# The first attention layer: eight batch rows written out instead of looped

## What was changed

On TensorE, ScalarE and GpSimd the loop over rows 0 to 6 and the separate row 7 become one Python loop that writes out eight rows. On VectorE the same is done for rows 1 to 6. With `b` a Python number, every count and address in `row(b)` is a constant.

```diff
--- before.py
+++ after.py
@@ -555,9 +555,8 @@
                     if i > 1:
                         pe.wait_ge(rope_mult, i - 1)
                     project(0, i, SLOT[i])
-                with pe.Fori(0, B - 1) as b:
-                    row(b)
-                row(B - 1, last=True)
+                for b in range(B):
+                    row(b, last=b == B - 1)
 
             @block.scalar
             def _(act):
@@ -655,9 +654,8 @@
                 turn_x(0)
                 for i in range(NT):
                     take_v(0, 0, i, SLOT[i])
-                with act.Fori(0, B - 1) as b:
-                    row(b)
-                row(B - 1, last=True)
+                for b in range(B):
+                    row(b, last=b == B - 1)
 
             @block.vector
             def _(dve):
@@ -787,10 +785,8 @@
                 turn_x(0)
                 for i in range(NT):
                     rope(0, i, SLOT[i])
-                row(0, first=True)
-                with dve.Fori(1, B - 1) as b:
-                    row(b)
-                row(B - 1, last=True)
+                for b in range(B):
+                    row(b, first=b == 0, last=b == B - 1)
                 for i in range(NT):
                     stats(B - 1, i)
                 dve.wait_ge(stats1_done, NT * B + NT)
@@ -850,9 +846,8 @@
                 pool.sem_inc(o_lo_done, 1)
                 for i in range(NT):
                     rotate(0, i)
-                with pool.Fori(0, B - 1) as b:
-                    row(b)
-                row(B - 1, last=True)
+                for b in range(B):
+                    row(b, last=b == B - 1)
```

## What the kernel has to compute

```python
def _L0_attn_ref(x, Wq, Wk, Wv, Wo, bo):      # 16 heads of 64
    q, k, v = (split_heads(x @ W) for W in (Wq, Wk, Wv))
    q, k = apply_rope(q), apply_rope(k)
    sim = jnp.einsum('bid,bjd->bij', q, k) * scale
    sim = jnp.where(causal[None], sim, -jnp.inf)
    attn = jax.nn.softmax(sim, axis=-1)
    out = jnp.einsum('bij,bjd->bid', attn, v)
    return merge_heads(out) @ Wo + bo

def _L0_ffn_ref(x, w_gate, w_up, w_down):     # hidden 768, weights dequantized from integers
    h = jax.nn.silu(x @ wg.T) * (x @ wu.T)
    return h @ wd.T

xn = _layernorm(x)
x = x + _L0_attn_ref(xn, ...) * _silu(_L0_ffn_ref(xn, ...))
```

## The kernel as it stood

| | |
|---|---|
| time, median of 3 | 2100.8 us |
| time of the profiled execution | 2100.51 us |
| its span | 2098.8 us |
| mean granted TensorE clock | 0.977 of full |
| TensorE matmuls busy | 1930.3 us (92%), 12160 instructions |
| VectorE busy | 1442.2 us (69%), 2908 |
| ScalarE busy | 1288.3 us (61%), 3069 |
| GpSimd busy | 666.4 us (32%), 1032 |
| instruction queues q8 and q14 | 1.46 MB and 0.70 MB, 0.3% and 0.1% of 16 engines' span |

### Profiler output for the unedited kernel

One profiled execution on the slowest core, in us unless ns is written; L12 is line 12 of the kernel. 1 busy time (PEld: TensorE's weight loads), 2 busy tenths in 40 slices (PEclk: granted clock), 3 DMA queues, 4 the chain that ended last, 5 costly groups with the idle time before them and its releaser, 6 DMA issues. The chain is left out here.

```text
span 2098.8 us, 39214 instructions
## 1 busy us (share of the span) xinstructions
PE 1930.3 (92%) x12160; PEld 1474.2 (70%) x12160; DVE 1442.2 (69%) x2908; ACT 1288.3 (61%) x3069; POOL 666.4 (32%) x1032
## 2 busy tenths in 40 slices
PE   1999999999999999999999689994999999999997
PEld 1877878777878788788788578883556556656653
DVE  5785885876858858858678554422777777777773
ACT  3675674664656746646566565531686786776774
POOL 0353452543543534525435223332001011011012
PEclk9999999999999999999999889997899999999999
DMA  6110211111111111111111373312000011011001
GB/s 221 41 41 25 49 41 33 40 32 42 42 32 41 42 32 44 39 42 36 26 41 41 118 275 105 103 61 100 4 18 22 30 50 50 0 50 50 0 31 40
DMA packets 72942, 111.82 MB, mean 53 GB/s; under 512 B 5952, under 2 KB 46784, under 8 KB 72256
## 3 DMA queue, kind: packets, MB, share of 16 engines
q1 hardware_dynamic: 72224, 108.62, 17.5%
q10 hardware_dynamic: 544, 1.05, 0.2%
HBM read 55.12 MB, written 20.97 MB: 36 GB/s over the span
## 5 line engine op out<-in xcount | busy, mean ns | idle before, releaser
L1518 DVE TENSOR_REDUCE nm<-ps 128x1 f32<-128x512 f32 x512 | 336.8, 687 | 114.6 <-PE ps L1377 110.8
L1629 ACT ACTIVATE pt<-pst 128x512 f32<-128x512 f32 x512 | 296.0, 602 | 142.4 <-PE pst L1385 141.4
L805 POOL TENSOR_SCALAR pr<-pr,rinv 128x128 f32<-128x128 f32 (+3 forms) x512 | 264.8, 538 | 359.4 <-DVE rinv L691 359.4
L570 ACT ACTIVATE pr<-sc,nmax 128x128 f32<-128x128 f32 (+3 forms) x512 | 266.2, 528 | 141.3 <-DVE nmax L680 139.8
L811 POOL TENSOR_TENSOR qk<-ra,rb 128x256 f32<-128x256 f32 x256 | 183.9, 740 | 243.5 <-DVE rb L702 187.6
L680 DVE TENSOR_REDUCE nmax<-sc 128x1 f32<-128x128 f32 (+3 forms) x512 | 219.9, 483 | 57.8 <-PE sc L405 57.6
L1377 PE MATMUL ps<-kb,qb 96*128 96x512 f32 x512 | 238.2, 467 | 12.6 <-DVE nm L1518 10.0
L1385 PE MATMUL pst<-qb,kb 128*128 128x512 f32 x512 | 208.1, 408 | 6.7 <-ACT pt L1629 3.6
L403 PE MATMUL sc<-k,qs 128*128 128x256 f32 (+2 forms) x512 | 205.4, 403 | 1.3 <-DMA k<-k 1.2
L1377 PEld LDWEIGHTS ps<-kb,qb 96*128 96x128 f32 x512 | 97.7, 191 | 144.2 <-DVE nm L1518 95.6
L417 PE MATMUL w<-ident,pr 128*128 128x128 f32 x1280 | 172.1, 282 | 22.7 <-DVE rb L702 18.1
(11 more groups left out here) (203 smaller groups left out, 4703.5 us busy)
## 6 DMA issues: line engine op xcount, KB each, us to landing
k<-k SPq DMA_DIRECT2D x256, 128.0 KB, 2.2
raw<-in_w SPq DMA_DIRECT2D x16, 704.0 KB, 5.5
raw<-in_w SPq DMA_DIRECT2D x8, 640.0 KB, 5.1
xa<-in_x SPq DMA_DIRECT2D x2, 2048.0 KB, 13.8
x<-in_x SPq DMA_DIRECT2D x8, 512.0 KB, 3.6
x_scratch<-x SPq DMA_DIRECT2D x8, 512.0 KB, 3.4
xt_hi_scratch<-xt_hi SPq DMA_DIRECT2D x1, 4096.0 KB, 13.6
xt_lo_scratch<-xt_lo SPq DMA_DIRECT2D x1, 4096.0 KB, 23.3
```

The costliest lines, as they stand in the source:

```text
L570: act.activation(pr[:, h, SOFF[i]:SOFF[i] + (i + 1) * P], sc[:, bank, at:at + (i + 1) * P], ACT.Exp, bias=nmax[:, h, i:i + 1], accum_out=r ...
L805: pool.tensor_scalar(p, p, rinv[:, h, i:i + 1], 1.0, ALU.mult, ALU.mult).then_inc(scaled, 1)
L1518: dve.tensor_reduce(nm[:, g % 2, i, h:h + 1], ps[:, i % 2, :], AXX, ALU.max, negate=True).then_inc(max_done, 1)
L1629: act.activation(pt[:, g % 2, h, i, :], pst[:, i % 2, :], ACT.Exp).then_inc(exp_done, 1)
```

## Timing with the edit

Change in run time: -1.0%.

| | before | after |
|---|---|---|
| time, median of 4 runs each | 2101.24 us (2099.96 to 2102.17) | 2079.57 us (2079.46 to 2081.89) |
| span of the profiled execution | 2098.8 us | 2077.8 us |
| instructions in the trace | 39214 | 36138 |
| mean granted TensorE clock | 0.977 | 0.980 |

The ratio is 0.9900, with a 95% interval of 0.9883 to 0.9917: 21.7 us less, about twice the 11 us forecast and outside the range of 2086 to 2095 us.

What follows compares the result with a forecast made beforehand. TensorE was taken to bound the kernel, its matmuls busy 138 of every 143 us of a looped row. Removing six turns, 10.5 us (11.0 by matmul distance), with nothing gained inside rows, gave 2090.0 us, range 2086 to 2095.

Steps and rivals of the forecast that it cites:

- TensorE's turn: Between the output projection's last matmul and the next row's first: 1.75 us saved at each of six boundaries, 10.5 us together.
- Inside a row I expect nothing: Within a row: no gain, since looped row 6's waits are for other engines' work and written-out row 7 shows similar ones.
- My check of the sum: Mean looped row of 143.15 us against row 6 running into row 7, 141.40 us: 1.75 us saved per row.
- The other engines' turns: At the row boundary: VectorE's, ScalarE's and GpSimd's turns lie in the same spot, already within the 1.75 us.
- The way to the other side: In seven written-out rows: late-fetched code stalls an engine, 3 us each, giving about 2111 us; slower had chance 0.05.

## Afterwards

### Why the prediction was right in part, and too small

The kernel went from 2101.2 to 2079.6 us. The main cause is the turn of TensorE's hardware loop, 10.9 us between the rows. The forecast had it, and missed two more: register arithmetic for addresses on VectorE, 4.2 us, and fewer stretches of half clock, 4.8 us. So the time fell below the forecast range, whose lower end was 2086 us.

- **TensorE's turn: right, in place and size.** The forecast was 1.75 to 1.84 us for each of six turns, 10.5 to 11.0 us. From the last matmul of the output projection to the first of the next row the traces show 1.68, 1.66, 2.20, 2.11, 2.03 and 1.97 us before and 0.12 us six times after: 10.9 us. With TensorE alone written out the kernel took 2087.6 us where the kernel before took 2099.8, 12.2 us less. With TensorE's loop over pairs of rows in the otherwise written-out kernel, two turns are left and it took 2083.8 us, 4.2 us more than with none. In all these traces TensorE's own branch covers the gap.
- **"Inside a row I expect nothing": the step that failed.** The sum put the inside of a row at nothing. I argued that the waits in a looped row and in the written-out row 7 were about the same, from their totals. They were not, and it was there to be read: at the start of the down projection TensorE waited 0.68 us for VectorE in a looped row, and from the matmul before to the projection's first one it was 1.02 us, against 0.33 us in row 7. VectorE worked out the addresses of four statistics instructions a row in registers, two operations ahead of each, and they held up the in-order stream behind which the down projection waits. That is 6 x 0.69 = 4.2 us. With VectorE alone written out this distance was 0.33 us and the kernel took 2093.3 us, 6.5 less than the kernel before. With VectorE looped and only those addresses made constant (the statistics then are of the wrong rows) it was 0.26 us and the kernel took 2080.9 us, 1.3 us above the full change.
- **My check of the sum came out right for the wrong reason.** Row 6 lasts 141.40 us, and I took the 1.75 us to the other rows' mean of 143.15 as all that a loop costs. But row 6 was itself a looped row: the difference of two looped rows holds only the turn. The row to compare with was a written-out one, which now lasts 139.55 us. That 1.75 also fits the turn so closely is in part luck: the mean went by the start of the loop's head, which in row 0 lies 0.94 us ahead of the first matmul and in row 6 about 0.1 us, and it holds row 0, written out on VectorE, with only 141.19 us. From matmul to matmul the mean is 143.02 us.
- **The granted clock: a term that the sum didn't have.** In the profiled execution before, each of rows 1 to 6 held 3.4 us at half clock, after only two of them. Matmul by matmul against a row at full clock, five of the six cost 1.0 to 1.05 us each and the sixth, at the very start of a row, 1.6 us; the two after cost 1.9 us together. The difference is 4.8 us. The traces bear out the price of one, not why there are fewer. Five were seen with TensorE's six turns and VectorE written out, three with two turns, and three, one, none, three and two in the five traces without a turn of TensorE. Stretches within 0.3 us of a row's start occurred only where TensorE turned (three in two traces); the others start 32.6 to 35.1 us into a row, also without turns, from 0.3 us before to 1.3 us after the end of a wait of TensorE for VectorE of 2.2 to 2.3 us, which every row has. Whether the turn causes some or only shifts the row against them stays open, and so this part of the gain is measured in one execution of each kernel and not explained.
- **The sum.** 10.9 (turns) + 0.6 (the matmul behind each) + 4.2 (down projection) + 4.8 (clock) = 20.5 us, as much as the block's last matmul starts earlier (1185.36 to 1164.83 us). Two shifts of about 0.1 us a row, one lost about 33 us into it and one won back at about 112 us, nearly cancel. Another 0.4 us came behind the block. The medians are 21.7 us apart, but in the later runs the kernel before took 2099.8 and 2099.1 us where it had taken 2101.2, so 1.5 to 2 us of the 21.7 are scatter.
- **The other engines' turns: right.** VectorE's turn takes 2.8 to 3.05 us and stands on TensorE's heels, but with TensorE written out and VectorE looped the down projection started no later in its row than before: VectorE started its first product 1.2 us late and had caught up by the sixth. With ScalarE and GpSimd looped and the other two written out the kernel took 2079.7 us, the same as all four.
- **The way to the other side, late fetching of straight code at 3 us a row: it did not come.** In the kernel after, rows 1, 2, 3 and 5, at full clock, lie within 0.04 us of one another, and the two instruction queues moved less than before (1.21 and 0.47 MB, before 1.46 and 0.70).

### What to carry to other kernels

Look for what a hardware loop costs in three places: the turn on the engine that bounds it (here 1.8 us are left of a branch of 3.3 to 3.9 us), addresses computed in registers ahead of short instructions on an engine that others wait for within the row, and only then register counts in waits, which cost nothing here. To size it, compare a looped pass with a written-out one instruction by instruction, not a looped pass with another looped one, and not by totals of waits. If all code can't be written out, two rows in a pass on TensorE left two turns of six to pay here (2083.8 us). On VectorE two rows in a pass gave 2081.0 us, 1.4 us above the full change; constant addresses for the four short instructions gave 2080.9 us, but with the wrong statistics, and a right form of that was not run.

### What the runs showed of the hardware

- A taken branch back over a row occupies TensorE's sequencer for 3.32 to 3.86 us (six in the kernel before), an untaken one for 83 ns; of the one looked at here about 2.2 us disappear under matmuls that had been queued. On VectorE it is 2.8 to 3.05 us from the branch to the next operation, on GpSimd 0.24 to 0.27 us.
- The price of register operations ahead of an instruction was not in proportion to their number here: from none to four a row 0.24 us, from four to eight another 0.5 us, in the distance that TensorE sees.
- Written-out code of eight rows brought in fewer bytes over the instruction queues than the loop of seven and one: 1.68 MB together instead of 2.16 MB. With TensorE alone written out queue q8 fell from 1.46 to 1.21 MB and q14 stayed at 0.70; with two turns of TensorE left q8 moved 1.33 MB; with VectorE alone written out q14 fell from 0.70 to 0.57 MB. The likely reading is that each turn of these two engines brings code in again, and that this makes their branches long; no run here shows the one or the other directly.
